# Attention stage: one written-out order per batch on all engines, mask products apart from their scores

**Profile.** How to read it: one execution, slowest core, us unless ns; L and a number is a source line. 1 busy time by engine, 2 the same in 40 slices (tenths; PEclk the granted TensorE clock), 3 DMA queues, 4 the chain that set the end, 5 groups by cost and what they waited for, 6 DMA issues and landing times. The chain is left out here.

```text
span 1715.1 us, 44218 instructions
## 1 busy us (share of the span) xinstructions
PE 1634.8 (95%) x15774; PEld 960.0 (56%) x15774; DVE 1177.5 (69%) x2655; ACT 946.9 (55%) x1844; POOL 889.7 (52%) x756
## 2 busy tenths in 40 slices
PE   7899999999999999999999999999898998999988
PEld 4566666666666666566666666666444343444344
DVE  5865665666766898666656656666787887788466
ACT  5655555555655333555555555565434776677623
POOL 2755755755843587667567567564541222222232
PEclk9999999999999999999999999999998999999799
DMA  4200000000001222000000000000002111111000
GB/s 138 81 28 1 0 0 0 0 0 0 2 14 26 56 59 50 1 2 2 1 0 0 0 0 0 1 2 2 1 1 51 26 27 27 26 27 26 2 13 37
DMA packets 23835, 31.31 MB, mean 18 GB/s; under 512 B 3722, under 2 KB 20234, under 8 KB 23572
## 3 DMA queue, kind: packets, MB, share of 16 engines
q1 hardware_dynamic: 23700, 29.49, 6.6%
HBM read 10.47 MB, written 2.10 MB: 7 GB/s over the span
## 5 line engine op out<-in xcount | busy, mean ns | idle before, releaser
L550 POOL TENSOR_TENSOR scratch<-scratch 128x512 f16<-128x512 f32 x379 | 440.3, 1162 | 419.3 <-ACT scratch L726 419.1
L1200 DVE SCALAR_TENSOR_TENSOR scratch<-psum,scratch 128x512 f32<-128x512 f32 x512 | 352.9, 689 | 312.1 <-ACT scratch L721 173.2
L726 ACT ACTIVATE scratch<-scratch 128x512 f16<-128x512 f32 x512 | 322.4, 630 | 433.2 <-DVE scratch L1200 433.2
L1737 PE MATMUL psum<-ffn_down_hi,scratch 128*128 128x128 f16 x2048 | 369.5, 219 | 1.7 <-POOL scratch L550 1.7
L1738 PE MATMUL psum<-ffn_down_lo,scratch 128*128 128x128 f16 x2048 | 369.4, 219 | 0.0
L1739 PE MATMUL psum<-ffn_down_hi,scratch 128*128 128x128 f16 x2048 | 369.3, 219 | 0.0
L721 ACT ACTIVATE scratch<-psum 128x512 f32<-128x512 f32 x512 | 297.1, 581 | 0.4 <-PE psum L1701 0.2
L1599 DVE TENSOR_REDUCE scratch<-psum 128x2 f32<-128x1024 f32 (+3 forms) x256 | 202.4, 821 | 62.3 <-PE psum L2170 59.3
L1737 PEld LDWEIGHTS psum<-ffn_down_hi,scratch 128*128 128x128 f16 x2048 | 200.5, 98 | 60.1 <-POOL scratch L550 3.6
L1738 PEld LDWEIGHTS psum<-ffn_down_lo,scratch 128*128 128x128 f16 x2048 | 200.5, 98 | 56.1 <-issue 0.3
L1699 PE MATMUL psum<-x_hi,ffn_up_hi 128*128 (+1 forms) x512 | 195.5, 382 | 7.5 <-DVE scratch L1200 7.3
(11 more groups left out here) (222 smaller groups left out, 2624.1 us busy)
## 6 DMA issues: line engine op xcount, KB each, us to landing
scratch<-scratch SPq DMA_DIRECT2D x96, 128.0 KB, 2.7
raw<-in_ffn_w_dram SPq DMA_DIRECT2D x8, 768.0 KB, 4.5
ffn_up_hi<-scratch SPq DMA_DIRECT2D x32, 128.0 KB, 2.7
x_tok<-in_x_dram SPq DMA_DIRECT2D x8, 256.0 KB, 6.6
out_dram<-x_tok SPq DMA_DIRECT2D x8, 256.0 KB, 2.0
raw<-in_lin_dram SPq DMA_DIRECT2D x1, 1092.0 KB
con_sb<-in_con_dram SPq DMA_DIRECT2D x1, 410.5 KB, 4.6
con_sb<-in_con_dram SPq DMA_DIRECT2D x1, 320.5 KB, 3.5
```

Source lines behind the costliest of these rows:

```text
L550: pool.tensor_tensor(h_lo[r], h32[r], h_hi[r], ALU.subtract).then_inc(s_plo, 1)
L726: act.activation(h_hi[k % HSLOTS], h32[k % HSLOTS], ACT.Copy).then_inc(s_hhi, 1)
L1200: dve.scalar_tensor_tensor(h32[k % HSLOTS], bank(5 + k % 2), W_DOWN, gate_act[k % 2], ALU.mult, ALU.mult).then_inc(s_h, 1)
L1737: pe.matmul(dst, h_hi[r][:, cols], hi, start=k % FC == 0 and n == 0, stop=False, skip_group_check=True)
```

**Timings so far.**

| | before |
|---|---|
| median of 3 runs | 1718.56 us |
| profiled execution, own time | 1716.8 us |
| its span in the profile | 1715.1 us |
| PE busy | 1634.8 us, 95% |
| DVE busy | 1177.5 us, 69% |
| ACT busy | 946.9 us, 55% |
| POOL busy | 889.7 us, 52% |
| first and last start of a by-key score (L2153) | 1307.2 and 1626.3 us |

**Reference program.**

```python
x = x + 0.5 * _L0_ffn_ref(_layernorm(x), ...)      # gated experts
x = x + _L0_attn_ref(_layernorm(x), ...)           # linear recurrence
x = x + 0.5 * _L0_ffn_ref(_layernorm(x), ...)
x = x + 0.5 * _L1_ffn_ref(_layernorm(x), ...)      # top-1 experts
x = x + _L1_attn_ref(_layernorm(x), w_qkv, w_o)    # the stage of this change
x = x + 0.5 * _L1_ffn_ref(_layernorm(x), ...)

def _L1_attn_ref(x, w_qkv, w_o):
    qkv = jnp.einsum('bsm,qhkm->qbhsk', x, w_qkv)
    Q, K, V = qkv[0], qkv[1], qkv[2]
    scores = jnp.einsum('bhsk,bhtk->bhst', Q, K) / sqrt(d_k)
    scores = jnp.where(causal, scores, -jnp.inf)
    attn = jnp.einsum('bhst,bhtk->bhsk', softmax(scores), V)
    return attn_cat(attn) @ w_o.T
```

**Modification.** On every engine the loops over batches and their `if` tables give way to a body that lists the calls of one batch in a fixed order, and the body is written out for all eight batches. `by_query` is split: `causal` now adds the mask in a call of its own. The helpers take over the waits of their call sites, some calls stand at other places, and the loads of a batch's four query stacks go ahead of those of its key stacks. The listing is cut to the head of each engine's batch; the rest of the batch is written in the same way.

```diff
-                def stack(b, g):
+                def q_load(b, g):
                     sp.wait_ge(s_mqlo, b + 1)
                     if b > 1:
                         sp.wait_ge(s_p2, SCORED + KT * (NG * (b - 2) + g + 1))
                     sp.dma_start(q_stack[b % 2][g], stack_rows(q_parts, g)).then_inc(s_mqst[g], 16)
+
+                def k_load(b, g):
                     sp.wait_ge(s_mklo, b + 1)
+                    if b > 1:
+                        sp.wait_ge(s_p2, SCORED + KT * (NG * (b - 2) + g + 1))
                     sp.dma_start(k_stack[b % 2][g], stack_rows(k_parts, g)).then_inc(s_mkst[g], 16)
 
                 def max_rows(u):
@@ -502,13 +505,25 @@
                     sp.dma_start(q_stack[b % 2][g][MAX_ROW:P:HR, :], max_row[0:HG * SUB, :]).then_inc(s_mmax[g], 16)
 
                 for g in range(NG):
-                    stack(0, g)
+                    q_load(0, g)
+                    k_load(0, g)
                 max_rows(0)
-                for u in range(UNITS - 1):
+                for b in range(NB):
+                    u, more = NG * b, b < NB - 1
                     max_rows(u + 1)
-                    if u % NG == 0 and u // NG < NB - 1:
-                        for g in range(NG):
-                            stack(u // NG + 1, g)
+                    if more:
+                        q_load(b + 1, 0)
+                        q_load(b + 1, 1)
+                        q_load(b + 1, 2)
+                        q_load(b + 1, 3)
+                        k_load(b + 1, 0)
+                        k_load(b + 1, 1)
+                        k_load(b + 1, 2)
+                        k_load(b + 1, 3)
+                    max_rows(u + 2)
+                    max_rows(u + 3)
+                    if more:
+                        max_rows(u + 4)
...
+                    mask(u, 0, 0)
+                    mask(u, 0, 1)
+                    mask(u, 0, 2)
+                    mask(u, 0, 3)
+                    mask(u + 1, 1, 0)
+                    if prep:
+                        prep_rstd(n0 + SUB * b + LEAD)
+                    mask(u + 1, 1, 1)
...
+                def body(b):
+                    odd, u, before, more = b % 2, NG * b, b > 0, b < NB - 1
+                    prep = b < NB - 2 or ph["next"]
+                    exps(u, 0, 0)
+                    exps(u, 0, 1)
+                    exps(u, 0, 2)
+                    exps(u, 0, 3)
+                    exps(u, 0, 4)
+                    max_copy(u + 1, (b, 1))
+                    exps(u, 0, 5)
+                    if before:
+                        values(u - 1)
+                    exps(u, 0, 6)
+                    exps(u, 0, 7)
+                    exps(u, 0, 8)
+                    exps(u, 0, 9)
+                    if more:
+                        q_high(b + 1)
+                    exps(u, 0, 10)
+                    exps(u, 0, 11)
+                    exps(u + 1, 1, 0)
+                    exps(u + 1, 1, 1)
+                    if more:
+                        k_high(b + 1)
...
+                def body(b):
+                    odd, u, before, more = b % 2, NG * b, b > 0, b < NB - 1
+                    prep = b < NB - 2 or ph["next"]
+                    nx, bx = n0 + SUB * b + LEAD, (b + 2) % NB
+                    if prep:
+                        prep_bn(nx, SUB * bx)
+                    maxima(u + 2, 2, 0)
+                    maxima(u + 2, 2, 1)
+                    maxima(u + 2, 2, 2)
+                    maxima(u + 2, 2, 3)
+                    if before:
+                        normalise(u - 1, b - 1, 3, 1 - odd)
+                    maxima(u + 2, 2, 4)
+                    if more:
+                        q_low(b + 1)
+                    maxima(u + 2, 2, 5)
+                    if prep:
+                        prep_aggr(nx)
+                    maxima(u + 3, 3, 0)
+                    if more:
+                        k_low(b + 1)
...
 
                 def q_proj(b, at=7):
                     pe.wait_ge(s_xlo, n0 + SUB * b + SUB)
+                    if at == 7:
+                        pe.wait_ge(s_mTc, NG * (b - 1) + 2)
                     three(bank(at), wq, parts(b)).then_inc(s_mqp, 1)
 
                 def k_proj(b, at=7):
@@ -2132,12 +2231,25 @@
                     three(bank(at), wk, parts(b)).then_inc(s_mkp, 1)
 
                 def v_proj(b):
+                    pe.wait_ge(s_mTc, NG * (b - 1) + 3 if b else 1)
                     for n in range(SUB):
                         ins = three(bank(7, n * P, (n + 1) * P), [xchunk(t, b, n, 0) for t in (x_hi, x_lo)], wv)
                     ins.then_inc(s_mvp, 1)
 
-                def max_rows(u, g):
-
+                def max_rows(b, g):
+                    u = NG * b + g
+                    if g == 0 and b > 1:
+                        pe.wait_ge(s_mout, b - 1)
+                    if g == 1 and b == 0:
+                        pe.wait_ge(s_mv_in, 1)
+                    if g == 1 and b > 0:
+                        pe.wait_ge(s_xlo, n0 + SUB * b + LEAD)
+                    if g == 2 and b < NB - 1:
+                        pe.wait_ge(s_mklo, b + 2)
+                    if g == 3 and b < NB - 1:
+                        pe.wait_ge(s_mv_in, b + 2)
+                    if (g > 1 and b == NB - 1) or (g == 0 and b == 1):
+                        pe.wait_ge(s_mTc, u)
                     pe.wait_ge(s_p1used, QT * (u + 1) + 2)
                     pe.transpose(bank(7, 0, P)[0:HG * SUB], neg_max[g % 2], ident).then_inc(s_mTp, 1)
 
@@ -2154,18 +2266,20 @@
                                         start=True, stop=True)
                     ins.then_inc(s_p2, 1)
 
-                def by_query(u, b, g, n, odd):
+                def by_query(u, g, n, odd):
                     first, pieces = query_tile(n)
                     if n == 0:
-                        pe.wait_ge(s_mqst[g], 16 * (b + 1))
-                        pe.wait_ge(s_mkst[g], 16 * (b + 1))
+                        pe.wait_ge(s_mqst[g], 16 * (u // NG + 1))
+                        pe.wait_ge(s_mkst[g], 16 * (u // NG + 1))
                     pe.wait_ge(s_p1used, QT * u + n + 1)
                     for m, (i, at) in enumerate(pieces):
                         for x in range(2):
                             rows = head(first + x)
                             pe.matmul(bank(2 * (n % 2) + x, at, at + (i + 1) * P), q_stack[odd][g][rows, i * P:(i + 1) * P], k_stack[odd][g][rows, 0:(i + 1) * P],
                                       start=m == 0, stop=False, skip_group_check=True)
-                    for m, (i, at) in enumerate(pieces):
+
+                def causal(u, n):
+                    for i, at in query_tile(n)[1]:
                         for x in range(2):
                             ins = pe.matmul(bank(2 * (n % 2) + x, at + i * P, at + (i + 1) * P), ident_b, keys_after,
                                             start=False, stop=True, skip_group_check=True)
...
-                PV_AT = (1, 3, 5, 5)
-
-                def body(b, odd, first, prep, more):
-                    for g in range(NG):
-                        u = NG * b + g
-                        follows = not (first and g == 0)
-                        before = (u - 1, b - (g == 0), (g - 1) % NG, odd ^ (g == 0))
-                        for t in range(KT):
-                            if follows:
-                                for j in range(SUB):
-                                    if PV_AT[j] == t:
-                                        weighted_values(*before, j)
-                            by_key(u, b, g, t, odd)
-                            if t % 2 == 0 and (more or g < NG - 2):
-                                by_query(u + 2, b + (g + 2) // NG, (g + 2) % NG, t // 2, odd ^ (g >= NG - 2))
-                            if t == MAX_AT[g] and (more or g < NG - 1):
-
-                                if g == 0 and first:
-                                    pe.wait_ge(s_mv_in, 1)
-                                if g == 0 and not first:
-                                    pe.wait_ge(s_xlo, n0 + SUB * b + LEAD)
-                                if g == 1 and more:
-                                    pe.wait_ge(s_mklo, b + 2)
-                                if g == 2 and more:
-                                    pe.wait_ge(s_mv_in, b + 2)
-                                if g == 3 and not first:
-                                    pe.wait_ge(s_mout, b)
-                                if (g in (1, 2) and not more) or (g == 3 and first):
-                                    pe.wait_ge(s_mTc, u + 1)
-                                max_rows(u + 1, (g + 1) % NG)
...
-                body(0, 0, True, True, True)
-                with pe.Fori(0, NB // 2 - 2) as pair:
-                    for odd in (1, 0):
-                        body(2 * pair + 2 - odd, odd, False, True, True)
-                body(NB - 3, 1, False, True, True)
-                body(NB - 2, 0, False, ph["next"], True)
```

(247 more changed lines are left out.)

83 lines of the change are left out of this document (53 added, 30 removed).

**Estimate beforehand.** The prediction took TensorE to bound the attention stage. From 1718.6 us it took off 6 us for the loop and 10 us for the waits, giving 1702.6, rounded to 1703 us, with a range of 1688 to 1720.

**Outcome.** Run time went down by 3.4%.

The kernel after took 1661.12 us (median of 4 runs, 1658.52 to 1663.59) against 1719.95 us for the kernel before: a ratio of 0.9658 with a 95% interval of 0.9625 to 0.9691, so 59 us less. The profiled execution took 1661.94 us, its span is 1660.2 us. In the experiment that moves the masks alone one run of four came out in a slower state, so its ratio is of the other three.

A forecast was written before the change was run, and what follows sets the result against it.

The forecast's parts named there:

- the step on the waits: At by-key scores behind exponentials in attention: 1.2 of 2.8 us of waits a batch goes, 10 us over eight batches.
- TensorE bounds the stage.: In the attention stage: TensorE is the limit, busy 18.79 of 20 us in a steady stretch.
- The loops cost about 6 us.: At the attention's jump back over batches: straight-line code has no such jump, so about 6 us is taken back.
- Other products fill those waits; moving the masks only delays VectorE.: Between pairs of by-key tiles: other products stand before awaited exponentials; VectorE, with 17% idle, should absorb seeing its scores later.
- The strongest way to the other side: late masks hold up VectorE.: At VectorE's maxima: TensorE waits for their banks, adding 19 us, ending at 1731 us; slower by over 0.5% had chance 0.12.

**Why the prediction was wrong: the step on the waits was too small.**

The main cause of the 59 us (1719.95 to 1661.12 us) is a shorter attention batch on TensorE, 33.2 us where the profiled kernel before took 38.8 us in its quickest full batches and 40.0 us on the mean of seven, and not the loops. Two things make up the 5.6 us between 38.8 and 33.2. About 1.7 us is overlap: scores by query now stand beside by-key scores of other row groups (a row group is the 32 rows of one head) and start together with them. The other 3.9 us came with a new order of all engines, in which by-key scores hardly wait for ScalarE any more. The first part is shown by two experiments; the second is read from the traces, and no experiment takes it away alone.

- "TensorE bounds the stage." Right. It was 92% busy and is 99.6% busy now, 39.82 of 40 us, with VectorE at 38.28.
- "The loops cost about 6 us." Right in kind, a little small. With the loops alone written out the kernel took 1707.4 us against 1716.5, 9.0 us less.
- "Of 2.8 us of waits a batch, 1.2 us goes, over eight batches 10 us." This is the step that failed. A batch lost 38.8 - 33.2 = 5.6 us beside loops and clock, over eight batches 45 us. Even all of the 2.8 us would have been 22 us. The 2.8 us is the sum of six waits and was read from the idle time of the matmuls. But TensorE also waits ahead of its weight loads, while earlier matmuls still count as busy: there by-key scores stood 13.1 us in 40 us behind exponentials, and 3.4 us in the kernel after. Not all of these 9.7 us was lost time, but the row that was used showed under a quarter of the waits. And one term was put at nothing: the overlap of the scores. In the kernel before, four score matmuls of 512 columns held TensorE for 0.53 us, as two of them shared a row group, and in the kernel after for 0.33 us. With the row groups of the scores by query swapped in the new kernel, so that they collide with the by-key tiles beside them, it took 1675.7 us, 14.6 us more, and 34.9 us a batch.
- "Other products fill those waits; moving the masks only delays VectorE." The masks were taken as neutral on TensorE. (Most of them stand behind one or two by-key tiles, as was said; three of the 24 in a batch still follow their scores directly.) With each mask product put back right behind its scores in the new order, the kernel took 1701.2 us, 40 us more, at unchanged places of all else and with 4.3 us of waits for exponentials in 40. Its batch has 96 runs of one tile shape (unbroken stretches of matmuls of 32 by 128, 128 by 128, 128 by 32 or 128 by 16) instead of 69, and its score runs take 13.8 instead of 10.7 us. The kernel before had 65 runs, so fewer runs is not what the change brought. The new order puts more kinds of product between the by-key tiles, and moving the masks is what keeps the runs at 69. With the scores moved down to their masks instead, it took 1671.8 us, so the distance between the two is not the point.
- "The strongest way to the other side: late masks hold up VectorE." It did not come. (Its sum, 1718.6 - 6 + 19, is 1732 and not 1731 us.) VectorE's wait for masks fell from 6.5 to 0.3 us in 40 us. It is not an empty threat, though. In the old order with only the masks moved behind the next by-key tile, the kernel took 1832.4 us, some 112 us more. VectorE's wait for masks rose from 37.2 to 81.7 us in 200, a batch had 92 runs of one tile shape where there were 65, and the clock was at half for long stretches. The new kernel with VectorE's old order took 1740.1 us, and VectorE waited 10.8 us in 40 for masks.

The steps from before to after that were measured: loops written out, 9 us; TensorE's calls shifted in the otherwise old order, so that scores by query stand between by-key tiles of other row groups, a further 13 us, to 1694.5 us; the rest, 33 us, came only with the new order of all engines. The second step is the same from both sides: 13 us won in the old order, 14.6 us lost in the new one, 1.7 us a batch each time. In the last step the waits for exponentials go, from 12.9 to 3.4 us in 40 us. That the uneven load of value products makes them was a theory that fell: with them spread over the unit and the rest of the old order kept, the kernel took 1694.3 us, 11.4 us of the waits stayed, and TensorE waited elsewhere, at its transposes. Nor is it enough that the waits go: with the masks put back they are gone, and a batch still takes 37.9 us. Which of ScalarE's moves takes the waits away stays open.

**What to carry to other kernels.**

Where matmuls of few rows stand together, look at which row groups the neighbours use and whether they start together; where they alternate with full-height ones, count the changes of tile shape. The busy share of TensorE shows neither. Read the waits at the weight loads as well as at the matmuls before you price an order. In a pipeline over several in-order engines, an order is changed on all of them at once: VectorE's old order beside the new one of the rest cost 79 us here, and moving the masks alone in the old order some 112 us.

**What the runs showed of the hardware that was not expected.**

Four score matmuls of 512 columns held TensorE for 0.33 us when their row groups differed, and for 0.53 us when two of them (kernel before) or two pairs (row groups swapped) shared one. A change of tile shape cost some 90 to 100 ns (57 ns between two mask products, 149 ns from a mask product to a value product).

With only the masks moved, the granted clock stood at 0.50 for 68 us in one piece. In the 10 us before it fell TensorE was busy 9.30 us with 91 matmuls. The kernel before kept 1.00 in a stretch where it was busy 18.04 of 20 us with 185, about the same. Before another fall of the same run it was busy 7.24 of 10 us. Both kernels have the same products; only their order differs, and what made the clock fall is not shown. Once it is at half, the busy share hides it: 19.95 of 20 us, but with 123 matmuls. In the kernel after the clock is 1.00 in every stretch of 20 us from 1330 to 1570 us, and 0.74 in the one behind them, where TensorE was busy 14.37 of 20 us.
